# Layer 0: one block instead of two, the router first, and two weight slots for the chosen experts instead of all three experts

**Profile.** How to read it: one execution, slowest core, us unless ns; L and a number is a source line. 1 busy time by engine, 2 the same in 40 slices (tenths; PEclk the granted TensorE clock), 3 DMA queues, 4 the chain that set the end, 5 groups by cost and what they waited for, 6 DMA issues and landing times. The chain is left out here.

```text
span 1759.0 us, 21810 instructions
## 1 busy us (share of the span) xinstructions
PE 1498.3 (85%) x7034; PEld 1025.7 (58%) x7034; DVE 1146.7 (65%) x2429; ACT 604.9 (34%) x859; POOL 340.3 (19%) x382
## 2 busy tenths in 40 slices
PE   0399979898855884799999999599999999999969
PEld 0366757576634552577777777455555555555447
DVE  5575875858754544555555544388888888888427
ACT  4223233232312431011111111016666666666632
POOL 2243342433411320000000000002122221221211
PEclk9988988889876987799999999759999999999979
DMA  7200010100004433000000000221221211211032
GB/s 258 105 1 1 0 49 0 48 1 1 24 26 151 161 123 114 31 22 27 25 19 19 22 11 4 48 42 28 42 43 28 55 29 29 55 29 29 1 133 83
DMA packets 48600, 84.27 MB, mean 48 GB/s; under 512 B 8899, under 2 KB 16657, under 8 KB 48506
## 3 DMA queue, kind: packets, MB, share of 16 engines
q1 hardware_dynamic: 41874, 78.13, 15.1%
q10 hardware_dynamic: 6632, 4.97, 0.9%
HBM read 58.54 MB, written 24.26 MB: 47 GB/s over the span
## 5 line engine op out<-in xcount | busy, mean ns | idle before, releaser
L1502 ACT ACTIVATE f_prob<-f_bank 128x1024 f32<-128x1024 f32 (+3 forms) x384 | 302.1, 811 | 187.7 <-PE f_bank L1599 183.9
L1522 DVE CUSTOM_DVE_ANT_0 f_bank<-f_bank,f_mask 128x128 f32<-128x128 f32 (+3 forms) x512 | 247.7, 504 | 67.4 <-PE f_bank L1581 54.6
L1581 PE MATMUL f_bank<-f_kst,f_qst 96*128 96x512 f32 (+3 forms) x768 | 271.1, 398 | 14.3 <-DMA f_qst<-q_scr 12.2
L1581 PEld LDWEIGHTS f_bank<-f_kst,f_qst 96*128 96x128 f32 x768 | 148.3, 197 | 161.5 <-DVE f_mx L1522 58.0
L1599 PE MATMUL f_bank<-f_qst,f_kst 98*128 98x512 f32 (+3 forms) x768 | 210.3, 357 | 1.2 <-ACT f_prob L1502 1.2
L1470 POOL TENSOR_SCALAR_AFFINE_SELECT f_prob<-f_prob 128x256 f32<-128x256 f32 x256 | 103.9, 406 | 434.5 <-ACT f_prob L1502 430.9
L1525 DVE TENSOR_REDUCE f_mx_first<-f_bank 128x1 f32<-128x512 f32 x256 | 175.9, 687 | 5.9 <-PE f_bank L1581 4.3
L1617 PE MATMUL f_bank<-f_prob,f_vst 128*32 128x512 f32 (+3 forms) x1536 | 164.5, 500 | 1.0 <-ACT f_prob L1502 0.9
L37 PE MATMUL d_bank<-xtl,d_wgh 128*128 (+1 forms) x352 | 143.1, 407 | 8.8 <-DMA d_zz<-z_gu_scr 8.8
L1187 ACT ACTIVATE d_hs<-d_bank 128x512 f32<-128x512 f32 (+1 forms) x44 | 26.3, 598 | 348.5 <-PE d_bank L39 348.5
L1599 PEld LDWEIGHTS f_bank<-f_qst,f_kst 98*128 98x128 f32 x768 | 130.3, 192 | 19.8 <-ACT f_prob L1502 9.3
(11 more groups left out here) (225 smaller groups left out, 2759.5 us busy)
## 6 DMA issues: line engine op xcount, KB each, us to landing
f_qst<-q_scr SPq DMA_DIRECT2D x32, 384.0 KB, 6.2
q_scr<-c_qh SPq DMA_DIRECT2D x32, 256.0 KB
wst<-L_ffn_w SPq DMA_DIRECT2D x6, 1024.0 KB, 5.7
f_kst<-k_scr SPq DMA_DIRECT2D x32, 192.0 KB, 5.3
d_qw<-L_ffn_qweight_gu SPq DMA_DIRECT2D x40, 128.0 KB, 2.5
xall<-L_attn_x SPq DMA_DIRECT2D x2, 2048.0 KB, 16.5
xb<-L_attn_x SPq DMA_DIRECT2D x4, 1024.0 KB, 5.3
x_d<-xb SPq DMA_DIRECT2D x4, 1024.0 KB, 4.3
```

The lines of the kernel that those rows point to most:

```text
L1502: act.activation(prob[:, c // 2 % 2, c % 2 * 2:c % 2 * 2 + 2, lo:], score_bank[c % 2][:, :, lo:], ACT.Exp, scale=D ** -0.5).then_inc(exp_d ...
L1522: dve.tensor_tensor_reduce(sc, sc, mask[:, CH - w:CH], 1.0, LEAST, ALU.add, ALU.max, mx[:, u, h % 2, h // 2, q:q + 1]).then_inc(spare_free, 1)
L1581: pe.matmul(spare[v][:, 0:w], qst[0:M_ROW, u, h // 2, q * P:q * P + P], kst[0:M_ROW, u, h % 2, at:at + w], start=True, stop=True).then_inc ...
```

**Old kernel.**

| what | value |
|---|---|
| median of 3 runs | 1755.26 us (1753.25 to 1760.97) |
| profiled execution, its own time | 1760.71 us |
| its span | 1759.0 us |
| PE busy in the span | 1498.3 us (85%) |
| DVE, ACT, POOL busy | 1146.7, 604.9, 340.3 us |
| mean granted TensorE clock | 0.914 |

**Computes.**

```python
xn = _layernorm(x, axis=-1)
s = _L0_attn_ref(xn, ...)          # attention within a token, over its 16 x 16 head dimensions
g = _silu(_L0_ffn_ref(xn, ...))
x = x + s * g
# _L0_ffn_ref, h = xn; vision_len = int(s * 0.3)
modality_ratio = mean(abs(h[:, vision_len:])) / (mean(abs(h[:, :vision_len])) + 1e-08)   # per batch
gate_scores = softmax(concatenate([h, modality_ratio]) @ gate_w + gate_b)
top_val, top_idx = top_k(gate_scores, 2)
top_val = top_val / (sum(top_val) + 1e-08)
pre = einsum('bsd,edf->ebsf', h, w1) + b1                    # 3 experts, 512 x 512
act = stack([tanh(pre[0]), gelu(pre[1]), silu(pre[2])])
expert_out = einsum('ebsf,efd->ebsd', act, w2) + b2
for i in range(2):
    j = top_idx[:, 0, i]           # the first token of a batch chooses its two experts
    moe_out = moe_out + top_val[..., i:i + 1] * expert_out[j, batch_idx]
```

**Change tried.** Both blocks become one. The router comes first: statistics and magnitudes of the first two chunks (one batch), then the ranks, then SyncE reads two indices and loads w1 and w2 of the chosen experts alone. Slot 0 holds expert 2 or 0, slot 1 expert 1 or 0. Since which function belongs to a slot is known only in the data, every hidden tile computes tanh and silu (slot 0) or tanh and gelu (slot 1), each with input and bias scaled by 0 or 1, and VectorE adds the two; ScalarE copies the sum to the fp32r high part and VectorE subtracts. The next batch's two experts are loaded in the same slots during the second and third chunk. The loops are written out, and the gate at a chunk's end is one silu instead of a tanh. The activations `ah` and `al` have three buffers, and the second product runs two hidden tiles behind the first. The diff, cut to its core:

```diff
-        w1h, w1l = sb("w1h", [P, EXPERTS, KT, E], F32R), sb("w1l", [P, EXPERTS, KT, E], F32R)
-        w2h, w2l = sb("w2h", [P, EXPERTS, KT, E], F32R), sb("w2l", [P, EXPERTS, KT, E], F32R)
...
+        SL, UB, WB, AB = 2, 3, 3, 3
+        NF = SL * KT
+        BT = TILES // B
+        QB = 3 * NB
+        BR = 32 + EXPERTS
...
+        w1h, w1l = sb("w1h", [P, SL, KT, E], F32R), sb("w1l", [P, SL, KT, E], F32R)
+        w2h, w2l = sb("w2h", [P, SL, KT, E], F32R), sb("w2l", [P, SL, KT, E], F32R)
+        wst = sb("wst", [P, WB, KT, E])
...
-                for n in range(2 * EXPERTS):
-                    w, e = (w1, w2)[n % 2], n // 2
-                    if n == WB - 1:
-                        sp.wait_ge(q_summed, 1)
-                    if n >= WB:
-                        sp.wait_ge(lo_done[n % WB], n // WB)
-                    sp.dma_start(wst[:, n % WB], w[e].rearrange("(k p) f -> p k f", p=P)).then_inc(w_in[n % WB], 16)
-                    if n == WB - 1:
-                        sp.wait_ge(b2_split, 1)
-                        sp.dma_start(b2p[1:2].bitcast(F32), b2l[:, :, :].bitcast(F32)).then_inc(b2_in, 16)
...
+            for c in range(2):
+                sp.dma_start(xb[:, c], xv[:, c]).then_inc(xin[c], 16)
+            sp.dma_start(qst, Wq.rearrange("(k p) d h -> p k (d h)", p=P)).then_inc(qkv_in, 16)
+            sp.dma_start(w3f[:, :, NB:2 * NB], Wk.rearrange("(k p) d h -> p k (d h)", p=P)).then_inc(qkv_in, 16)
+            sp.dma_start(w3f[:, :, 2 * NB:3 * NB], Wv.rearrange("(k p) d h -> p k (d h)", p=P)).then_inc(qkv_in, 16)
+            sp.dma_start(w3f[:, :, QB:QB + EXPERTS], gate_w[0:E].rearrange("(k p) e -> p k e", p=P)).then_inc(qkv_in, 16)
+            for c in range(2, CHUNKS):
+                sp.dma_start(piece(c), xv[:, c]).then_inc(xs_in[c - 2], 16)
+            sp.dma_start(xb[:, 2], xv[:, 2]).then_inc(xin[2], 16)
+
+            def weights(n, which):
+                w = (w1, w2)[n % 2]
+                sp.dma_start(wst[:, n % WB], w[bass.ds(which, 1)].rearrange("e (k p) f -> p (e k) f", p=P)).then_inc(w_in[n % WB], 16)
+
+            sp.wait_ge(routed, 1)
+            first = [sp.value_load(idx[0:1, 0, s:s + 1], min_val=0, max_val=EXPERTS - 1) for s in range(SL)]
+            weights(0, first[0])
+            sp.wait_ge(w3_lo, 1)
+            weights(1, first[0])
+            weights(2, first[1])
+            sp.wait_ge(w1_ready, 1)
+            weights(3, first[1])
+            sp.wait_ge(routed, 2)
+            second = [sp.value_load(idx[0:1, 1, s:s + 1], min_val=0, max_val=EXPERTS - 1) for s in range(SL)]
+            sp.wait_ge(w2_ready, 1)
+            weights(4, second[0])
+            sp.wait_ge(w1_ready, 2)
+            weights(5, second[0])
+            sp.wait_ge(w2_ready, 2)
+            weights(6, second[1])
+            for c in range(CHUNKS):
+                u = c % UB
+                sp.wait_ge(x1_ready, (c + 1) * TPC)
                 sp.dma_start(x1v[:, c], xb[:, u]).then_inc(xout[u], 16)
-                sp.wait_ge(xout[u], 16 * (CHUNKS // 2))
+                if c == 0:
+                    sp.wait_ge(xout[0], 16)
+                    sp.dma_start(xb[:, 0], xv[:, UB]).then_inc(xin[0], 16)
+                    sp.wait_ge(w1_ready, 3)
+                    weights(7, second[1])
+            sp.wait_ge(xout[0], 32)
+            sp.wait_ge(xout[1], 16)
+            sp.wait_ge(xout[2], 16)
...
+            def low_part_w2(n):
+                pool.wait_ge(hi_done, n + 1)
+                s = n % 4 // 2
+                pool.tensor_tensor(w2l[:, s], wst[:, n % WB], w2h[:, s].bitcast(F32), ALU.subtract).then_inc(w2_ready, 1)
...
+            scales(0)
+            scales(1)
+            pool.wait_ge(w3_hi, 1)
+            pool.tensor_tensor(w3l[:, :, :], w3f, w3h[:, :, :].bitcast(F32), ALU.subtract).then_inc(w3_lo, 1)
+            scales(2)
+            scales(3)
+            pool.wait_ge(lrow_ready, B)
+            scores(0, 0)
+            low_part_w2(1)
+            for c in range(CHUNKS):
+                if c > 0:
+                    scores(c, 0)
                 for t in range(TPC):
                     if t + 1 < TPC:
+                        scores(c, t + 1)
+                    mix(c, t)
+                    if t == 0 and c % 2 == 0:
+                        low_part_w2(4 * (c // 2) + 3)
+                if c == 1:
+                    low_part_w2(5)
...
+            def magnitudes(c):
+                act.wait_ge(piece_in(c), 16)
+                act.wait_ge(mean_done, c + 1)
+                act.drain()
+                for t in range(TPC):
+                    k = c * TPC + t
+                    act.activation(bank[:, (2, 3, 6, 7)[t]], piece(c)[:, t], ACT.Abs, bias=nmean[:, k:k + 1],
+                                   accum_out=abs_sum[:, k:k + 1]).then_inc(abs_done, 1)
...
+            def high_part_w(n):
+                s = n % 4 // 2
+                act.wait_ge(w_in[n % WB], 16 * (n // WB + 1))
+                if n >= 4:
+                    last = NF + s * KT + KT
+                    act.wait_ge((f1_ps, f2_step)[n % 2], last)
+                act.activation((w1h, w2h)[n % 2][:, s], wst[:, n % WB], ACT.Copy).then_inc(hi_done, 1)
+
+            def functions(c, m):
+                g, b, s, n = c * NF + m, c // 2, m // KT, m % KT
+                act.wait_ge(f1_ps, g + 1)
+                for i, f in enumerate((ACT.Tanh, (ACT.Silu, ACT.Gelu)[s])):
+                    to = (t0[:, m % 2], bank[:, 2 + m % 2])[i]
+                    mm = act.activation(to, bank[:, 2 + m % 2], f, bias=b1m[:, b, s, i, n:n + 1], scale=msk[:, b, s, i:i + 1])
+                mm.then_inc(act_ready, 1)
+
+            def high_part_a(c, m):
+                g = c * NF + m
+                act.wait_ge(sum_ready, g + 1)
+                if g >= AB:
+                    act.wait_ge(f2_step, g - AB + 1)
+                act.activation(ah[:, g % AB], bank[:, 2 + m % 2], ACT.Copy).then_inc(ah_ready, 1)
+
+            def gate_silu(c, t):
+
+                act.wait_ge(moe_ready, c * TPC + t + 1)
+                if c + 1 < CHUNKS:
+                    act.wait_ge(qkv_ready, (c + 1) * TPC + t % 2 + 3)
+                if t >= 2:
+                    act.wait_ge(x1_ready, c * TPC + t - 1)
+                act.activation(bank[:, t % 2], moe[:, t], ACT.Silu).then_inc(gate_ready, 1)
+
+            def first_slot(c):
+                act.wait_ge(f2_step, c * NF + KT)
+                act.wait_ge(coef_ready, c + 1)
                 for t in range(TPC):
+                    act.activation(moe[:, t], bank[:, 4 + t], ACT.Copy, scale=coef[:, t, 0:1]).then_inc(moe_first, 1)
...
+            magnitudes(0)
+            first_token(0)
+            normalize(0, 0)
+            normalize(0, 1)
+            magnitudes(1)
+            act.wait_ge(q_summed, 1)
+            act.activation(w3h[:, :, :], w3f, ACT.Copy).then_inc(w3_hi, 1)
+            high_part_x(0, 0)
+            normalize(0, 2)
+            high_part_x(0, 1)
+            normalize(0, 3)
+            high_part_x(0, 2)
+            high_part_x(0, 3)
+            magnitudes(2)
+            first_token(1)
+            magnitudes(3)
+            high_part_w(0)
+            high_part_w(1)
+
+            for c in range(CHUNKS):
+                for m in range(NF):
+                    if m == 0:
+                        act.wait_ge(masked, 2 + c // 2)
+                    functions(c, m)
+                    high_part_a(c, m)
+                    if m == 5:
+                        first_slot(c)
+                    if c == 0 and m in (0, 1):
+                        high_part_w(2 + m)
+                    if c == 1 and m in (4, 6):
+                        high_part_w(4 + (m - 4) // 2)
+                    if c == 2 and m in (0, 1):
+                        high_part_w(6 + m)
+                    if c > 0 and m < TPC:
+                        gate_silu(c - 1, m)
+                    if m == 1:
+                        act.wait_ge(gl_ready, c + 1)
+                        act.activation(gexp[:, :, :], gl[:, :, :], ACT.Exp).then_inc(gexp_ready, 1)
+                        exponentials(c, 0)
+                    if m in (2, 4, 6):
+                        exponentials(c, m // 2)
+                    if c + 1 < CHUNKS and m in (5, 6):
+                        normalize(c + 1, m - 5)
+                if c + 1 < CHUNKS:
+                    high_part_x(c + 1, 0)
+                    normalize(c + 1, 2)
+                    high_part_x(c + 1, 1)
+                    normalize(c + 1, 3)
+                    high_part_x(c + 1, 2)
+                    high_part_x(c + 1, 3)
+            for t in range(TPC):
+                gate_silu(CHUNKS - 1, t)
...
+            def route(b):
+
+                tiles = slice(b * BT, b * BT + BT)
+                dve.wait_ge(abs_done, (b + 1) * BT)
+                dve.wait_ge(rstd_done, 2 * b + 2)
+                dve.tensor_tensor(abs_sum[:, tiles], abs_sum[:, tiles], rstd[:, tiles], ALU.mult)
+                dve.drain()
```

(304 more changed lines are left out.)

474 lines of the change are left out of this document (137 added, 337 removed).

**Predicted.** TensorE was taken to set the pace where the change acts. From 1755 us, 116 came off for the chunks and 18 for the head, 20 were added for lost pace: 1641 us, 8 times in 10 between 1600 and 1688.

**Effect.** The edit saved 6.4% of the run time.

The kernel after takes 1641.32 us (median of 4 runs, 1638.72 to 1650.73), beside 1754.26 us (median of 4) for the kernel before: a ratio of 0.9359, 95% interval 0.9313 to 0.9404. It is faster by about 113 us.

The account below looks back on a forecast made before the run.

Parts of the forecast that it names:

- 29 us a chunk for the expert: Chunk loop: dropping one expert of three saves 26 us matmuls, 2 us hand-over, about 1 us bias; 116 us in four.
- The head: Before the first expert product: fewer tiles and weight matrices stand ahead, product at 74 instead of about 92 us, saving 18.
- The rest of the chunk: Chunk loop after the expert is dropped: a TensorE time of about 78 us a chunk.
- 5 us of lost pace: Each chunk: tanh, second function, sum, copy and subtraction per hidden tile with two banks give back 5 us, 20 in four.
- ScalarE's part of the chain: Each hidden tile: two functions at 0.69 us each plus a rounding copy; a table load is 1.28 us.
- VectorE loses 18 us of work a chunk: Chunk loop: VectorE's work falls by an estimated 18 us a chunk, but it waits for the copy eight times.
- The stretching of VectorE's operations beside GpSimd: Chunk loop: VectorE's SBUF-only subtraction stretches beside GpSimd's multiplications, 3.54 us in the mean; GpSimd multiplies some 40 us a chunk.
- The danger named for the other side: Every hidden tile reloads the table twice, chain over 13 us a tile, chunk 110 us, whole about 1765; chance of slower 0.03.

**Why the prediction was right in its sum, and which of its terms were not.**

The prediction said 1641 us, 1600 to 1688, and the kernel took 1641.32 us. That the two meet within 1 us is luck: terms of the sum erred in opposite directions.

- The main cause of the gain is the third expert that is no longer computed. The kernel before, with its loop over experts cut from three to two and its attention steps placed two to a hidden tile, took 1672.2 us beside 1758.3 us: 86 us, where the whole change gives 113. The mechanism held; its size did not. The prediction took 29 us a chunk for the expert (matmuls, bias and hand-over of the accumulating banks); without the expert alone the chunk shrank from 107.4 to 84.8 us, 22.6 us, and TensorE's waits for VectorE's low parts rose from 12.7 to 36.7 us.
- The head, all that runs before the first expert product, was said to give 18 us, with that product at 74 instead of 92 us. It gave 22.0 us: the product starts at 66.3 instead of 88.3 us. Right in size; both starts were put 4 to 8 us too late. Still, TensorE's last wait there is for the masks of the second batch's routing (6.2 us); that routing's first small operation on VectorE, 8 elements, took 4.45 us beside the low part of w2 on GpSimd (6.54 us), and ends with it.
- The rest of the chunk was said to be TensorE's 78 us (107.4 less 29). That was too long. With VectorE's sum left out and the tanh kept, a chunk takes 75.0 us although TensorE still waits 39.3 us in all for the low parts. So beside the 22.6 us of the expert the rearrangement gives about another 10 us a chunk, which the prediction did not count. Which part of it gives this (second product two tiles behind, a low part read from PSUM, the first hand-over done by ScalarE, one silu in place of tanh and two passes) was not separated.
- The step that failed is "5 us of lost pace" a chunk, 20 us in four, for computing two functions per hidden tile and joining them. Leaving the sum out, with both functions kept, took the kernel from 1641.3 to 1603.2 us and the chunk from 84.9 to 75.0 us: 38 us in all (42 by the ratios), about 10 a chunk. With the tanh left out the sum still costs 34 us (1635.4 against 1601.2 us).
- ScalarE's part of the chain that the prediction named is small: the tanh is worth 6 us with the sum in place (1641.3 against 1635.4 us; 12 by the ratios) and 2 us without it, neither clear of the intervals. What the sum costs VectorE is 22.2 us busy and 22.5 us waiting for the functions (6.6 us with the tanh out, where the sum still costs 34 us). Its waits for ScalarE's copy are no large part: 21.3 us with the sum, still 17.1 us without it. VectorE works its queue in order, so the low part that frees a bank comes later; with only two banks for hidden tiles, TensorE then waits, 64.5 us with the sum and 39.3 us without. How much is the sum's own busy time and how much its place in front of the copy was not separated.
- The estimate that VectorE loses 18 us of work a chunk was too high: over the three full chunks it was busy 76 us each before and 66 us after.
- The stretching of VectorE's operations beside GpSimd, which the prediction named too, is real, but its price stays open. Leaving out the attention's subtraction of the maximum (61 us of VectorE's time) took 13 us off (1628.3 us), and 2.5 us with tanh and sum also out (1601.2 against 1598.8 us). Yet VectorE's busy time fell by only 24 us, as 37 us came back in the next operations beside GpSimd: one on 4 values a partition took 4.2 us instead of 0.15.
- The first account after the result, that this stretching and not the function chain was the lost pace, expected 1626 to 1636 us for one function per tile; that run took 1601.2 us.
- The danger named for the other side, two table loads a hidden tile, did not come. There are 24 loads for the 64 function calls, as many with the tanh as without it: they follow the exponentials and the change of slot. The tanh needs none behind an exponential, a silu or a gelu. (The 1765 us named for that danger leave out the head's 18 us; with them the same terms give 1747.) By the Trainium skill, "ScalarE: Activation LUTs", section "Table sets: the hidden batching unit", the exponential's set also holds tanh; the trace agrees, in the run with the sum left out a tanh begins at 97.97 us directly behind the exponential of 97.64 us, with no load between.

The clock is no term of the gain: TensorE's granted clock over the expert products was 0.88 before and 0.87 after. It has a share in the price of the sum: without the sum it was 0.91, and the same 992 recorded matmuls took 247.3 instead of 259.7 us. So of the 38 us some 25 are shorter waits (64.5 to 39.3 us) and 12 shorter matmuls. The higher clock stands beside a TensorE that waits less; which follows from which was not tested.

**What to carry to other kernels.**

Dropping work from the engine that sets the pace gives about its matmul time, less what the next engine's queue now shows: here a third fewer expert matmuls, an estimated 26 us at 0.269 us each, took 22.6 us from a 107.4 us chunk, and TensorE's waits for VectorE rose from 13 to 37 us although VectorE got no new work. When a function is split in parts that another engine joins, price the join on that engine's queue and not by its own busy time: a sum on VectorE between two ScalarE steps cost 38 us in 32 tiles, over 1 us each, where its own busy time is 0.69 us. The second function on ScalarE, which had slack, cost 2 to 12 us, not clear of the intervals. And where one engine's operations stretch beside another's, leaving one out need not shorten the queue: look in the trace whether the next one has taken the stretch over.

**What the runs showed of the hardware.**

- VectorE operations with two SBUF inputs that began beside a running GpSimd tensor operation lasted until its end, down to the smallest seen: 256 elements a partition took 0.43 us with GpSimd idle and 4.40 us with a multiplication begun 0.45 us earlier; 8 took 4.45 us, and in the run without the subtraction of the maximum 4 took 4.2 us instead of 0.15. Where three GpSimd operations stood back to back, the wait lasted through all three: 11.92 us in the kernel after, 11.86 us in the run without the sum. Those that read one input from PSUM did not stretch: 0.69 us in the mean for the sums, low parts and residual additions after (`bank` and one SBUF tensor), where the low part with both inputs in SBUF took 1.36 us in the mean before. By the Trainium skill, "SBUF — State Buffer", section "SBUF: two separate sides", the two engines share a port pair under a lock that is held for the whole instruction; the trace agrees with this.
- Reading the PSUM bank instead of the SBUF copy is thus a way around it that the change took in passing; it was not tried alone.
